# Four-hop graph network on one core: both attention hops take their two exponents from one difference

### What is the reference?

```python
score = einsum('ehd,ehd->eh', q[dst], k[src]) / sqrt(HD) + edge_attr @ We + be
m     = segment_max(score, dst)
exp_s = exp(score - m[dst])
ssum  = segment_sum(exp_s, dst)
out   = segment_sum(exp_s / (ssum[dst] + eps) * v[src], dst)   # then @ Wo + bo, residual, layer norm
```

### What was edited?

VectorE no longer makes score less M and (pen min M before) less M as two differences. It makes one, score less (pen min M before), written to p. ScalarE takes relu of it and relu of its negative, and the exponent of minus each: F and p. The plan's places of the exponents, the sums and turn_sums are changed in kind 2. In the tables after each place stand the names of the signals.

```diff
@@ -930,17 +930,19 @@
         step.due(v, "M_first", L)
         V.tensor_tensor_scan(b["M"][:, 1:CH + 1], b["pen"][:], limit, b["M"][:, 0:1], ALU.min, ALU.max).then_inc(S("M"), 1)
         step.due(v, "M", L)
-        V.tensor_tensor(b["p"][:], score, b["M"][:, 1:CH + 1], ALU.subtract).then_inc(S("dz"), 1)
         V.tensor_tensor(b["F"][:], b["pen"][:], b["M"][:, 0:CH], ALU.min).then_inc(S("Dm0"), 1)
         step.due(v, "Dm0", L)
-        V.tensor_tensor(b["F"][:], b["F"][:], b["M"][:, 1:CH + 1], ALU.subtract).then_inc(S("Dm"), 1)
+        V.tensor_tensor(b["p"][:], score, b["F"][:], ALU.subtract).then_inc(S("dz"), 1)
 
     def run_weights(act, step, b, L):
 
         step.due(act, "dz", L)
-        nc.scalar.activation(b["p"][:], b["p"][:], ACT.Exp).then_inc(S("p"), 1)
-        step.due(act, "Dm", L)
-        nc.scalar.activation(b["F"][:], b["F"][:], ACT.Exp).then_inc(S("F"), 1)
+        nc.scalar.activation(b["F"][:], b["p"][:], ACT.Relu).then_inc(S("rise"), 1)
+        step.due(act, "rise", L)
+        nc.scalar.activation(b["p"][:], b["p"][:], ACT.Relu, scale=-1.0).then_inc(S("drop"), 1)
+        nc.scalar.activation(b["F"][:], b["F"][:], ACT.Exp, scale=-1.0).then_inc(S("F"), 1)
+        step.due(act, "drop", L)
+        nc.scalar.activation(b["p"][:], b["p"][:], ACT.Exp, scale=-1.0).then_inc(S("p"), 1)
 
     def run_sums(v, step, hop, L, value, bias, ready):
 
@@ -1776,8 +1778,8 @@
                 "load": (1, "ea_in pen_in"), "residual": (129, "xo x2b"),
                 "turn_x": (-37, "xsT_ps xdT_ps"), "copy_xT": (62, "xsT xdT"), "products": (78, "k_ps q_ps"),
                 "values": (173, "v_ps"), "copy_z": (73, "kb"), "qk": (118, "qk"), "scores": (81, "z_ps"),
-                "maximum": (157, "M_first M dz Dm0 Dm"), "gather": (-420, ""), "exps": (172, "p F"),
-                "sums": (192, "msg den num"), "scores_e": (54, ""), "turn_sums": (218, "den_rows"), "divisor": (276, "dn rd"),
+                "maximum": (157, "M_first M Dm0 dz"), "gather": (-420, ""), "exps": (165, "rise drop F p"),
+                "sums": (215, "msg den num"), "scores_e": (54, ""), "turn_sums": (240, "den_rows"), "divisor": (276, "dn rd"),
                 "widen_rd": (264, "rd_wide"), "turn_rd": (260, "rdT_ps"), "divide": (303, "oT"), "rows_o": (339, "wo_ps"), "h_res": (330, "h_res"),
                 **ln_plan("d", 400, 358, 425, 437), "x3_pre": (437, "dg x3_pre"), **ln_plan("e", 467, 483, 502, 509),
                 "store": (565, "stored"), "turn_q": (581, "x3T_ps"), "copy_q": (632, "x3T"),
@@ -1787,7 +1789,7 @@
                 "load": (-20, "ea_in pen_in ew_in q_in own_in"),
                 "turn_x": (20, "xsT_ps"), "copy_xT": (28, "xsT"), "residual": (254, "xo"), "products": (80, "z_ps"),
                 "gather": (-420, ""), "values": (142, "v_ps"), "copy_z": (147, "kb"), "qk": (152, "zl"),
-                "maximum": (204, "M_first M dz Dm0 Dm"), "exps": (228, "p F"), "sums": (272, "msg den num"),
+                "maximum": (204, "M_first M Dm0 dz"), "exps": (228, "rise drop F p"), "sums": (272, "msg den num"),
                 "turn_sums": (326, "den_rows"), "divide": (361, "dn rd divided"), "x4_pre": (406, "x4_pre"),
                 **ln_plan("f", 429, 473, 479, 602), "scatter": (612, "")}
         new_phase()
```

### Where does the old version spend its time?

One profiled execution on the slowest core, in us unless ns is written; L12 is line 12 of the kernel. 1 busy time (PEld: TensorE's weight loads), 2 busy tenths in 40 slices (PEclk: granted clock), 3 DMA queues, 4 the chain that ended last, 5 costly groups with the idle time before them and its releaser, 6 DMA issues. The chain is left out here.

```text
span 3890.8 us, 48029 instructions
## 1 busy us (share of the span) xinstructions
PE 2690.6 (69%) x11826; PEld 1743.6 (45%) x11826; DVE 3381.2 (87%) x7569; ACT 2536.9 (65%) x5535; POOL 2449.3 (63%) x2202
## 2 busy tenths in 40 slices
PE   5887887778861678865646655447888885777764
PEld 4555555555540344445545544434444442444442
DVE  5999999999987788858868869979999997998886
ACT  3788788888872476646646646647777775565554
POOL 4566565656650666517767767757766651777777
PEclk9999999999985787757677766759898887665565
DMA  3787876766652988827858867842322221333332
GB/s 102 190 201 202 197 198 198 199 198 194 202 180 81 262 253 251 251 103 241 266 195 251 266 204 245 249 129 82 91 82 90 83 78 49 109 100 93 95 95 65
DMA packets 402066, 644.05 MB, mean 166 GB/s; under 512 B 127455, under 2 KB 207720, under 8 KB 401790
## 3 DMA queue, kind: packets, MB, share of 16 engines
q1 hardware_dynamic: 332030, 527.96, 44.5%
q0 software_dynamic: 69760, 113.02, 11.5%
HBM read 347.78 MB, written 296.81 MB: 166 GB/s over the span
## 5 line engine op out<-in xcount | busy, mean ns | idle before, releaser
L1607 POOL DMA_INDIRECT gs_g<-table_xw,slot_idx x588 | 616.3, 1048 | 301.1 <-issue 260.3
L898 POOL DMA_INDIRECT gs_t<-table_x,slot_idx x392 | 436.7, 1114 | 309.0 <-POOLq L83 124.2
L507 POOL DMA_INDIRECT gs<-x,src_idx x200 | 215.8, 1079 | 344.8 <-DMA xd_rows<-gd 263.3
L1274 POOL DMA_INDIRECT slot_idx<-node_map,src_idx x200 | 248.7, 1243 | 185.6 <-DMA slot_idx<-node_map,src_idx 87.0
L378 PE MATMUL ps<-ident,own_g 128*128 128x128 f32 x588 | 140.3, 383 | 250.1 <-DVE own_g L1709 250.0
L1653 ACT ACTIVATE hT_g<-u_g 128x512 f32<-128x512 f32 x147 | 92.4, 629 | 334.7 <-DVE u_g L1721 334.7
L507 POOL DMA_INDIRECT gd<-x,dst_idx x200 | 242.9, 1214 | 60.9 <-issue 60.0
L1883 POOL DMA_INDIRECT out<-x_t,end_idx x196 | 233.4, 1191 | 61.6 <-issue 58.5
L495 POOL DMA_INDIRECT node_map<-slot_no,end_idx x200 | 224.0, 1120 | 60.9 <-issue 60.0
L898 POOL DMA_INDIRECT own_t<-table_x,own_idx x196 | 222.5, 1135 | 59.7 <-issue 59.4
L1714 DVE TENSOR_TENSOR_SCAN agg_g<-same_seg,agg_g,ps 128x512 f32<-128x512 uint8 x147 | 187.7, 1277 | 51.0 <-PE ps L378 51.0
(11 more groups left out here) (366 smaller groups left out, 9453.3 us busy)
## 6 DMA issues: line engine op xcount, KB each, us to landing
table_xw<-xw_b SPq DMA_DIRECT2D x147, 512.0 KB, 4.4
table_x<-x_b SPq DMA_DIRECT2D x98, 512.0 KB, 2.7
own_g<-table_xw SPq DMA_DIRECT2D x147, 256.0 KB, 4.1
x_in<-x SPq DMA_DIRECT2D x49, 512.0 KB
y_g<-table_x SPq DMA_DIRECT2D x49, 512.0 KB, 6.2
table_xw<-xw_g SPq DMA_DIRECT2D x98, 256.0 KB
out<-y_g SPq DMA_DIRECT2D x49, 512.0 KB, 3.2
pen_t<-pen_row SPq DMA_DIRECT2D x98, 256.0 KB, 3.7
```

The lines of the kernel that those rows point to most:

```text
L507: pool.indirect_dma_start(out=to[k % 3][:, j * D:(j + 1) * D], out_offset=None, in_=x, in_offset=bass.IndirectOffsetOnAxis(ap=of[:, n:n + ...
L898: pool.indirect_dma_start(out=self.B[L % RING][g][:, t * D:(t + 1) * D], out_offset=None, in_=table, in_offset=bass.IndirectOffsetOnAxis(a ...
L1274: pool.indirect_dma_start(out=slot_idx[:, t:t + 1], out_offset=None, in_=node_map, in_offset=bass.IndirectOffsetOnAxis(ap=src_idx[:, t:t + ...
L1607: pool.indirect_dma_start(out=gs[c % 6][:, j * D:(j + 1) * D], out_offset=None, in_=tables[layer], in_offset=bass.IndirectOffsetOnAxis(ap= ...
```

### What were the times without the change?

| what | value |
|---|---|
| median of 3 runs | 3887.15 us (3881.72 to 3888.54) |
| profiled execution, its own time | 3892.52 us |
| its span | 3890.8 us |
| busy share of the span | DVE 87%, PE 69%, ACT 65%, POOL 63% |
| kind 2, 2700 to 3200 us: busy | PE 411.61, DVE 483.67, ACT 390.76, POOL 337.57 us of 500; granted clock 0.90 |
| kind 3, 3400 to 3800 us: busy | PE 290.90, DVE 354.28, ACT 234.43, POOL 319.16 us of 400; granted clock 0.61 |
| POOL in kind 3, 3400 to 3800 us | 266 issues, with 81.1 us of gaps before them |
| L2095 (qk) in kind 2, 2700 to 3200 us | 37 chunks, 4.3 us of idle time before it |

### What was predicted before the run?

Kind 2's cycle through the divisor was taken to set the period: +3.2 hole, +1.2 relus, -0.6 step, -0.7 slack is +3.1 us, by 49 chunks 152 us, plus 15 for the clock: 4055 us, 8 in 10 between 3960 and 4150.

### What happened to the run time?

The kernel now needs 5.2% more time.

| what | before | after |
|---|---|---|
| median of 8 runs | 3887.85 us | 4092.28 us (4089.41 to 4096.07) |
| ratio | | 1.0525 (1.0514 to 1.0537) |
| profiled execution, its own time and its span | 3892.52, 3890.8 us | 4092.68, 4090.9 us |
| kind 2, from the first qk to the last (48 periods) | 640.1 us | 815.3 us |
| kind 3, from the first qk to the last (48 periods) | 535.9 us | 564.5 us |

What follows compares the result with a forecast made beforehand.

Steps and rivals of the forecast that it cites:

- Kind 3 would not change, since GpSimd's issues fill it.: Kind 3, 3400 to 3800 us: 319 us of GpSimd issues and 81 us of gaps fill all 400 us; nothing should alter.
- The saved VectorE step is worth 0.6 us a chunk in kind 2.: Kind 2, VectorE 97% busy and in order: removing L933 takes 0.6 us per chunk, 30 us over 49 chunks.
- a hole of 3.2 us a chunk before the divisor: Kind 2: divisor waits about 5.0 us of TensorE steps after qk, where VectorE reached it after 1.8 us: +3.2 per chunk.
- The relus add 1.2 us to the chain.: Kind 2, ScalarE: two more 128x512 passes of about 0.6 us between d.apply and the exponents, +1.2 us per chunk.
- The cycle: Kind 2: divisor, widen_rd, d.apply, exponents, copies of x, products and next qk were claimed to set the period.
- 0.7 us of slack before qk.: Kind 2: qk's inputs were estimated to have 0.7 us of slack before the change, subtracted from the loss per chunk.
- 15 us for the clock.: TensorE, less busy, may be granted a lower clock, as in kind 3 (0.61 against 0.90), lengthening its steps: 15 us added.
- The other side: TensorE catches up, existing waits fill the hole, both hops keep 0.6 us by 98 chunks: 3828 us; faster by over 0.2%: 0.10.

### Why was the prediction right about the time, and where its steps missed?

The forecast was 4055 us, between 3960 and 4150, and 4092 us was measured (+204 us, ratio 1.0525). The direction and the range held, and so did the place of the loss: some 167 us were forecast for kind 2 and 175 measured. That this sum came out so near is luck in part: one term was much too small, another too large, and kind 3, put at nothing, lost 29 us.

The main cause of the outcome is the two relus that ScalarE makes ahead of the exponents. With turn_sums and the sums at their old places 131 us of the loss stay (4025.4 us, ratio 1.0338); with the relus left out as well the kernel took 3858.9 us (0.9914), under the kernel before. That is 165 us for the two passes and what they set off. The second cause is turn_sums, the step that turns the sums of the exponents for the divisor: put back alone, it takes 72 us off the changed kernel (4027.3 us, 1.0341 against 1.0525). The saved VectorE step gives about 33 us. The three make up the measured 204 us, but only taken in this order, for the two causes overlap: the new order with the old arithmetic took 4138 us, some 240 us more than before, so that on top of that order the new arithmetic is even a gain of some 40 us. The new order without the relus was not run.

- *Kind 3 would not change, since GpSimd's issues fill it.* Failed. GpSimd is full in kind 3 both before and after, but its issues became longer. In the kernel before, gathers and scatters from the first to the last qk of kind 3:

```profile
L898 POOL DMA_INDIRECT gs_t<-table_x,slot_idx x182 | 219.6, 1207 | 55.6 <-issue 54.6 <-ACT x_t L349 0.6 <-PE ps L378 0.3
L1883 POOL DMA_INDIRECT out<-x_t,end_idx x173 | 208.9, 1208 | 54.6 <-issue 52.1 <-ACT x_t L349 2.4
```

and in the kernel after:

```profile
L898 POOL DMA_INDIRECT gs_t<-table_x,slot_idx x182 | 229.1, 1259 | 55.5 <-issue 54.9 <-ACT x_t L349 0.3 <-PE ps L378 0.3
L1885 POOL DMA_INDIRECT out<-x_t,end_idx x174 | 224.8, 1292 | 57.7 <-issue 52.4 <-ACT x_t L349 5.2
```

The mean of an issue went from 1.21 to 1.28 us. Issues and gaps together grew by 28 us, and kind 3 by 29 (535.9 to 564.5 us). With the old arithmetic in kind 3 alone it took 543.0 us, and with the relus left out 535.5 us. I had taken the time of an issue as fixed. ScalarE's chain shows too, here in the timeline of kind 3 after:

```profile
3706.80 0.69 DVE L935 TENSOR_TENSOR p_t<-qk_t,F_t 128x512 f32<-128x512 f32 x1
...
3707.53 0.63 ACT L940 ACTIVATE F_t<-p_t 128x512 f32<-128x512 f32 x1 [2.53 <-DVE p_t L935]
...
3708.84 1.28 ACT L943 ACT_TABLE_LOAD   x1
...
3711.31 0.69 DVE L953 SCALAR_TENSOR_TENSOR msg_t<-ps,p_t 128x512 f32<-128x512 f32 x1 [1.23 <-ACT p_t L945]
```

From the end of the difference (L935) to the sums (L953) lie 3.8 us: two relus, then the table load, then the exponents. Before, the load ran while VectorE was still at its scan; now it stands behind the relus, where the chain waits for it. The Trainium skill, "ScalarE: Activation LUTs", section "Table sets: the hidden batching unit", says that relu is in every table set, so a relu calls for no load. The trace agrees: the load stands between the relus and the first exponent. It stayed one load for each chunk's exponents, but later. This makes the period of the first chunks 10.96 us, against 10.26 before, but it does not set the hop's length: with the relus left out they had 9.64 us, and the hop took 535.5 us against 535.9 all the same, as the later chunks come at GpSimd's pace (in the changed kernel eight issues a chunk, 1.28 us and a gap of 0.32 us each, are 12.8 us, and the later periods are 12.9).

- *The saved VectorE step is worth 0.6 us a chunk in kind 2.* Right: with the relus left out and the old order kind 2 took 612.0 us against 640.1, and 28.1 us by 48 periods is 0.59.

- *turn_sums now stands behind scores, query and two turnings on TensorE, which opens a hole of 3.2 us a chunk before the divisor.* Right in mechanism, too large: the hole is 2.1 us. I priced TensorE's work up to the divisor at 5.0 us, the sum of its busy times before. In the changed kernel scores and query run at the clock's high level (1.12 and 1.02 us against 1.34 and 1.26), which brings the sum to 4.4 us, and each step begins before the last has ended, so that from the start of the scores to the divisor it is 3.9 us (2910.20 to 2914.14). In the period as a whole the order costs 1.5 us (kind 2 took 815.3 us with it and 742.5 with the old one, by 48). With the old arithmetic in the new order, scores and query ran at the low level more often (2.0 and 1.7 us), the hole was 4.1 us, and the kernel took 4138 us.

- *The relus add 1.2 us to the chain.* Mis-sized, the largest error: kind 2 with the relus and without, in the old order, is 742.5 against 612.0 us, 2.7 us a chunk. The passes themselves are 1.3 us (0.66 each from start to start). The rest is what they set off, as far as the traces tell: the products behind them fell to the clock's low level (2.04 and 1.82 us a chunk against 1.18 and 1.11), and the relus must wait for the difference. In the old order that wait is 0.2 us a chunk. In the changed kernel it is 0.9 us, in which the table load, now behind the relus, cannot run as it did before; no run keeps the relus and puts the load ahead of them.

- *The cycle runs divisor, widen_rd, d.apply, exponents, copies of x, products, next qk.* Nearly so. In the changed kernel d.apply is off it: behind the divisor it stays on VectorE, through the scan of M to the difference, and ScalarE waits for that.

- *0.7 us of slack before qk.* An estimate that no run measures by itself. In one period of the kernel before, the last product ended at 2912.37 and qk began at 2913.39, 1.0 us later.

- *15 us for the clock.* Too small. Idle turnings that only keep TensorE busy raised the granted clock of kind 2 from 0.79 to 0.88 and took 46 us off it (815.3 to 769.5). So a higher clock alone is worth about that much in the changed kernel; without the relus, in the old order, the clock was 0.95. The Trainium skill, "TensorE: Matmul & The Clock Gate", section "What's actually happening", says that the throttled level is the default and that activity releases it. The trace agrees: 0.79 became 0.88 by added work.

- *The other side, 3828 us if the order cost nothing and both hops kept 0.6 us a chunk.* It did not come about: even with the old order and the relus left out the kernel takes 3859 us, since kind 3 gives nothing.

What stays open: how the price of the order depends on the arithmetic. In kind 2 it is 73 us with the new arithmetic and 237 us with the old (877.4 against 640.1). The level at which scores and query run differs (1.12 and 1.02 us against 2.0 and 1.7), but why the low level falls on them in one kernel and on the products in the other was not tried. Nor was it tried which neighbour makes GpSimd's issues longer, or why kind 3 kept 7 us of its loss with its old arithmetic.

### What carries over to other kernels?

An engine that is 97% busy is not the only limit: where a second engine's chain (here ScalarE to TensorE and back to the next chunk's qk) has less slack than a pass takes, moving work to it can cost more than the pass, as waits on the ring grow and TensorE's clock falls with them. Here 0.6 us a chunk taken from VectorE gained 33 us, and 1.3 us a chunk given to ScalarE for it lost 165 us. Before moving a step in an in-order queue, list what it now stands behind and what those wait for: the den rows, placed behind the scores, wait for the next chunk's qk. Two changes that lengthen one ring have to be priced together: here the order cost 72 us beside the relus and some 240 us with the old arithmetic. Price such steps at both levels of the clock, not at the mean.

### What did the runs show of the hardware?

- The same two products took 1.41 and 1.32 us a chunk before and 1.96 and 1.89 us after. The low level (1.2 of 2.4 GHz) comes and goes within one chunk: in the changed kernel the granted clock was 1.00 from 2910 to 2914 us, 0.50 from 2917 to 2918, 1.00 from 2920 to 2921 and 0.50 from 2923 to 2926. Eight turnings of no use per chunk made the kernel 47 us faster.
- A GpSimd issue of an indirect transfer took from 1.0 to 2.0 us in kind 3 of the kernel before. In kind 3 of the changed kernel, of 92 issues whose first microsecond met the scan that makes num (L960, both inputs in SBUF), 89 took over 1.3 us; of 47 that met msg (L953, one input in PSUM), none did. The Trainium skill, "GPSIMD Engine Reference", section "1. Specifications", says that GpSimd shares its SBUF interfaces with VectorE and contends with instructions that have two SBUF inputs. The trace agrees for this scan, but not in general: of 72 issues that met the sum for the norm (L2172, two SBUF inputs) 4 were long. Nor is this scan the only one to stand out in the changed kernel: of 50 that met the scan of M (L931) 47 were long, where before it was 18 of 80, while for the scan of num it was 54 of 57. No run takes a scan away, so this is a coincidence in time and not a shown cause.
